# Issuing the load of x's first row tile from ScalarE's queue instead of SyncE's

**Profiler page.** The page is one execution under the profiler, slowest core; times in us unless marked ns, Lnnn a source line. Parts: engine busy times, 40 slices in busy tenths (PEclk is TensorE's granted clock), DMA queues, the critical chain, the costliest instruction groups (busy, mean ns, idle before and its releaser), DMA issues.

```text
span 104.7 us, 1873 instructions; the slowest of 8 cores (103.1 to 104.7 us)
## 1 busy us (share of the span) xinstructions
PE 97.9 (93%) x751; PEld 77.2 (74%) x751; DVE 66.5 (64%) x111; ACT 44.1 (42%) x58; POOL 38.4 (37%) x31
## 2 busy tenths in 40 slices
PE   4999668999998989999999999999999999999990
PEld 4999557999996976898589648766778885464570
DVE  0273769699103791779797979877935688745221
ACT  4213554685545559677404790084270021040000
POOL 4002062000809999997004429984400200200000
DMA  2989999998999956794060000049900000020222
GB/s 63 287 234 277 307 271 329 341 385 131 290 305 363 286 192 189 235 232 164 2 200 9 0 0 0 0 113 408 280 6 0 0 0 0 0 100 6 100 100 100
DMA packets 5944, 16.51 MB, mean 158 GB/s; under 512 B 560, under 2 KB 1072, under 8 KB 5936
## 3 DMA queue, kind: packets, MB, share of 16 engines
q1 hardware_dynamic: 4896, 14.29, 45.7%
q0 software_dynamic: 1040, 2.10, 6.8%
HBM read 14.29 MB, written 1.05 MB: 147 GB/s over the span
## 4 chain that ended last, share of the span: by engine, by line
PE 61%; DMA 19%; POOL 11%; issue 3%; SPq 2%; ACT 2%; DVE 0%; POOLq 0%
PE s_all L743 12%; PE bank_a L712 11%; PE bank_b L712 10%; DMA raw<-kvx 10%; DMA raw<-wq 9%; POOL wq_s L267 7%; PE bank_a L645 6%; PE bank_b L645 6%; PE bank_y L693 6%; PE s_all L663 3%; POOL x_s L322 2%; PE bank_d L696 2%; POOL kvx_s L267 2%; SPq L291 2%; PE s_all L679 1%
## 5 line engine op out<-in xcount | busy, mean ns | idle before, releaser
L267 POOL TENSOR_TENSOR wo_s<-raw,wo_s 128x1024 fp32r<-128x1024 f32 x6 | 15.3, 2559 | 12.4 <-ACT wo_s L347 12.3
L267 POOL TENSOR_TENSOR wq_s<-raw,wq_s 128x1024 fp32r<-128x1024 f32 x5 | 11.9, 2397 | 12.3 <-ACT wq_s L347 12.3
L469 DVE TRANSPOSE_TENSOR_REDUCE block_max<-s_all 128x32 f32<-128x1024 f32 x8 | 9.6, 1229 | 7.5 <-PE s_all L663 7.5
L645 PE MATMUL bank_a<-xt,wq_s 128*128 128x256 f32 x96 | 13.1, 288 | 0.4 <-POOL wq_s L267 0.4
L645 PEld LDWEIGHTS bank_a<-xt,wq_s 128*128 128x128 f32 x96 | 11.9, 190 | 2.1 <-issue 2.0
L743 PE MATMUL s_all<-ffn_s,xnt 128*128 128x512 f16 (+1 forms) x64 | 13.3, 366 | 0.0
L645 PE MATMUL bank_b<-xt,wq_s 128*128 128x256 f32 x96 | 12.9, 286 | 0.0
L712 PE MATMUL bank_a<-wo_s,y_s 128*128 128x512 f32 x48 | 12.8, 401 | 0.0
L645 PEld LDWEIGHTS bank_b<-xt,wq_s 128*128 128x128 f32 x96 | 12.2, 191 | 0.3 <-issue 0.2
L712 PE MATMUL bank_b<-wo_s,y_s 128*128 128x512 f32 x48 | 12.0, 394 | 0.0
L347 ACT ACTIVATE kvx_s<-raw 128x768 fp32r<-128x768 f32 (+2 forms) x9 | 7.0, 773 | 11.1 <-DMA raw<-kvx 11.1
(11 more groups left out here) (83 smaller groups left out, 140.4 us busy)
## 6 DMA issues: line engine op xcount, KB each, us to landing
raw<-wq SPq DMA_DIRECT2D x8, 512.0 KB, 10.1
raw<-wo SPq DMA_DIRECT2D x8, 512.0 KB, 5.6
raw<-kvx SPq DMA_DIRECT2D x7, 384.0 KB, 11.6
ffn_s<-ffn_w POOLq DMA_DIRECT2D x1, 2048.0 KB, 9.6
x_s<-x SPq DMA_DIRECT2D x2, 512.0 KB, 7.8
out<-x_s SPq DMA_DIRECT2D x3, 256.0 KB, 2.0
bo_s<-bo SPq DMA_DIRECT2D x1, 512.0 KB, 12.5
raw<-kvx SPq DMA_DIRECT2D x1, 256.0 KB, 3.2
```

Of the source, the lines that this page charges most:

```text
L267: engine.tensor_tensor(raw_part(i, LO), raw_whole(i), raw_part(i, HI).bitcast(F32), ALU.subtract).then_inc(done, 1)
L469: dve.tensor_reduce(block_max[:, 2 * h:2 * h + 2, HI, :], s_all[:, 2 * h:2 * h + 2, :].rearrange("p u (c s) -> p u c s", s=HD), AX, ALU.ma ...
L645: last = pe.matmul(q_bank[m % 2][:, 0:TOK], wq_s[m % WQN][:, w_part, k, :], xt[:, k, x_part, :], start=k == 0 and (w_part, x_part) == TERM ...
```

**Old kernel.**

- time, median of 3 (lowest to highest): 106.92 us (106.89 to 107.13)
- the profiled execution: its own time: 106.49 us
- its span on the slowest core (5): 104.7 us (cores: 103.1 to 104.7)
- granted TensorE clock, mean: 1.000 (core 6: 0.998)
- busy: PE, DVE, ACT, POOL: 97.9, 66.5, 44.1, 38.4 us
- HBM read, written: 14.29 MB, 1.05 MB

**Reference program.**

```python
x = x + xattn(layernorm(x), ctx, ctx, Wq, bq, Wk, bk, Wv, bv, Wo, bo)   # x, ctx: (16, 128, 1024) f32
x = x + ffn(layernorm(x), kernel, scale)
# xattn: Q = q@Wq+bq; K = ctx@Wk+bk; V = ctx@Wv+bv; softmax(Q K^T / sqrt(32)) V, heads joined, @Wo + bo
# ffn:   columns from 819 on times -4; scale * (x_ei @ kernel), kernel a 1024 x 1024 matrix of 0 and 1
```

**Change tried.** The load of `x[0:128]` into `x_s[0]` leaves the list of SyncE's loads, where it was the second, and is issued by ScalarE ahead of all its steps. The other loads keep their order; buffers, semaphores and all later steps stay as they were.

```diff
 LOADS = (
-    ("raw", 0), ("x", 0), ("raw", 1), ("raw", 2), ("raw", 3), ("raw", 4), ("x", 1), ("raw", 5), ("const", 0),
+    ("raw", 0), ("raw", 1), ("raw", 2), ("raw", 3), ("raw", 4), ("x", 1), ("raw", 5), ("const", 0),
...
@@ def _(act):
+            act.dma_start(x_s[0][:, :], x[0:P, :]).then_inc(x_loaded[0], 16)
             for step, *i in ACT_STEPS:
```

**Outcome.** Change in run time: +2.5%.

| | before | after |
|---|---|---|
| time, median of 4 runs each (lowest to highest) | 106.91 us (106.68 to 107.13) | 109.00 us (108.66 to 110.27) |
| the profiled execution: its own time | 106.49 us | 109.25 us |
| its spans by core | 103.1 to 104.7 us | 103.4 to 107.5 us |
| rounding of raw tile 0 begins, by core | 3.31 to 4.30 us | 4.58 to 7.37 us |

The kernel became slower: ratio 1.0249, 95% interval 1.0197 to 1.0302. In some executions of every kernel one die shows a lower clock and a longer span; a ratio with an interval leaves them out, a median given alone can include them.

What follows compares the result with a forecast made beforehand. The prediction took the load stream to bound the kernel up to about 39 us, through raw tile 4, and TensorE work after. It summed 106.92 - 0.2 + 0 = 106.7 us and predicted 106.75 us, range 106.1 to 107.4.

Steps and rivals of the forecast that it cites:

- What bounds the kernel there: Up to about 39 us the load stream bounds, engines full from 2.5 us; raw tile 4 waits for bytes, not its issue.
- The gain of 0.2 us: Ramp before 2.5 us and weak stretch from 4 to 6 us: estimated gain 0.2 us, bounded by 0.47 us of issuing.
- the delay of tile 0 and its absorption, the 0 in the sum: x beside raw tile 0 could add up to 0.7 us; 1.14 us of VectorE idle time should absorb it, so 0.
- The slack: VectorE idles 1.14 us before its split at 10.41 us, with GpSimd off the path: room for a later tile 0.
- ScalarE's issue costs nothing: Before 3.95 us ScalarE has only a table load of 1.28 us, so issuing x there costs nothing.
- The strongest way to a slower kernel: x and tile 0 delay each other beyond 1.14 us, or tile 4 comes later: about 107.4 us; slower by over 0.2%: 0.22.

**Why the prediction was wrong.**

**The main cause.** The change asked for 512 KB of x at the same moment (0.74 us) as for the 256 KB tile that starts the kernel, instead of 0.43 us behind it. That tile was taken up at 4.58 to 7.37 us instead of 3.31 to 4.30. TensorE, whose warm-up transposes (dummy work that keeps it busy) end at 5.2 to 5.9 us, stood idle for up to 3.1 us, and behind that ran at its lower level: on two cores the granted clock was 0.50 from 8 to 10 us (1.2 GHz), and the next 24 transposes took 3.5 to 4.7 us on four cores instead of 2.8 (3.05 on one core). One core of each pair was hit hard, and the metric is the slowest core: 106.91 us became 109.00. With the transposes ahead of the tile lengthened, so that TensorE was busy until it came, the changed kernel was 1.1% (0.9 to 1.4) over the kernel before instead of 2.5% (2.0 to 3.0). The kernel before lost 1.0% (0.6 to 1.3) by the same longer series, so about that much is TensorE's late start alone. With x put ahead of the tile on SyncE's queue alone the kernel was 3.0% slower (2.4 to 3.6), with no second queue in it.

**What bounds the kernel there** was said rightly for the loads, but not for what waits on the first of them. The forecast read that the DMA engines are full from 2.5 us on and that what matters is raw tile 4, whose bytes are the same in any order. Its load did land as before, at 11.6 to 12.6 us on the eight cores against 11.7 to 13.1. But the sum of bytes says nothing of the first tile, which had gone ahead of x and now did not. And on the four late cores tile 4 then lay unused: ScalarE rounded it at 14.87 to 16.22 us, since its list has the copy of the transposed x first, and that waited for TensorE (3.18 us on the slowest core). The path still ran through tile 4, but by way of TensorE and not of its load.

**The gain of 0.2 us** from an earlier ramp and a better filled stretch did not come. On the core that was slowest after the change the first 4 us moved 377 KB, and 433 KB before it; 228 GB/s from 4 to 6 us instead of 193 only made up for that.

**The step that failed** is the delay of tile 0 and its absorption, the 0 in the sum. The prediction named the very event, x sharing the engines with tile 0, but sized it at up to 0.7 us, half of the 1.4 us that 512 KB take at 370 GB/s, and set it against 1.14 us of idle time of VectorE before a later split. The delay was 2.0 us in the mean of the eight cores (from 3.91 to 5.96) and 3.1 at most. Two things were missing. Half would hold if x and tile 0 moved byte for byte; but from 2.5 to 4 us x's queue moved 2.45 MB on the eight cores and SyncE's 1.20, in about as many packets (603 and 622). At that ratio all 512 KB of x go beside tile 0's 256 KB, an estimate of 1.4 us at 370 GB/s and of 2.2 at 230. And 370 GB/s was the rate of one core of a pair in that stretch; the slower core of each pair got 229 to 257 GB/s there before the change and 221 to 251 after it, with 14 to 18 in the 2.5 us ahead of it (29 to 39 before). That neighbours compete in this way fits what the Trainium skill states in "HBM Reference", Specifications: two cores share a memory stack's bandwidth; the traces show the unevenness in pairs, not its place.

**The slack was read off the wrong engine.** VectorE's wait before its later split measures how long the loads behind could be late. The wait that came into being was TensorE's, for the first product. The prediction saw that TensorE would stand between its warm-up series but put no price of its own on it, and it left out TensorE's clock. On the slowest core the first product took 1.65 us and the 24 transposes 4.71, where that core had taken 1.10 and 2.78 before. TensorE isn't fast from the start (this core's first 19 transposes took 4.3 us, 0.227 us each, before and after), and an idle time there either puts off its becoming fast, as on this core, or takes the pace away again, as on the two cores at 0.50. The Trainium skill ("TensorE: Matmul & The Clock Gate", Part 1) says that the engine's clock is gated to 1.2 GHz when it is idle; the rows at 0.50 agree.

**ScalarE's issue costs nothing** held: its table load moved from 0.74 to 1.18 us and ended at 2.46, long before the tile. And two queues are no harm in themselves: with tile 0 and then x issued by ScalarE, and SyncE's loads held back until x was asked for (1.5 us), the first tile was taken up at 3.5 to 3.8 us and the kernel took 107.09 us against 106.56, with overlapping ranges.

**The strongest way to a slower kernel** was told with the right mechanism (x and tile 0 delay each other by more than the slack) and put at 107.4 us, with 0.22 for any slower kernel; it was short by 1.6 us, and the clock was not in it.

Not settled: how much of the 1.4 points between 2.5% and 1.1% is the lower clock and how much the idle time itself on each core; whether the larger packets are why x got twice the bytes, which no run varied; and why core 1 ended 2.1 us later though its transposes took 2.78 us (its tiles were on time up to the one rounded at 17.53 us, and the next was rounded at 20.04 us instead of 18.57, waiting for its load).

**What to carry to other kernels.**

A queue with loads in the order of their use is also a schedule: a load moved to a second queue no longer waits for those it stood behind, and takes its share from the one that is needed first. So ask of each load what stands beside it now and in what packets, and price the first tile by the slowest core's rate, not by a good one's. Then follow what waits for that tile through every engine's fixed list: a load that lands on time is of no use while the engine that takes it up waits for another. Where TensorE is kept busy by dummy work until the first tile comes, that work is tuned to the tile's arrival; a tile that is 1 to 3 us late can then cost the lower clock on top of its lateness. Dummy work that lasts until the latest core's tile has come bounded the loss at 1.1% here, but it costs 1.0% where the tile is on time.

**What the runs showed of the hardware.**

- Two queues asked at the same time were served about packet for packet, not byte for byte: after the change, from 2.5 to 4 us, SyncE's queue moved 61 to 93 packets a core and ScalarE's 48 to 106, of about 2 KB and 4 KB each. Of the engines' time SyncE's queue had 45.6% and ScalarE's 44.9% on core 0, but 32.8 and 65.3% on core 1. The Trainium skill ("DMA: Bandwidth & Descriptors", Queues, rings and completion order) states that an engine goes round robin between its queues, a packet at a time; by the packets, 603 to 622 over the eight cores, the trace agrees.
- That was not so when ScalarE's load came at 3.81 us behind seven loads of SyncE, the first of which had landed: its queue moved nothing before 8 us, and its 512 KB took 10.8 us to land. It was served roughly in the order of asking. What holds it back isn't shown.
- The same page (Issuing engines are not separate DMA queues) says that issuing from several engines saves only the issuing time. Here 0.47 us of it was saved, and the time rose by 2.1 us.
- TensorE began slow on every core, before and after the change: the first 19 transposes took 3.7 to 4.3 us on the eight cores after the change (0.195 us each or more) and 3.8 to 4.3 before it, where 24 took 2.78 us later (0.116 each). It became fast within them or behind them.
- The granted clock's column can stand at 1.00 where equal instructions take nearly twice as long (core 0: 0.196 us a transpose instead of 0.116). That trace has no record of the core's clock before 13.8 us. Both the column and the durations have to be read.
